# An LSTM after a low-rank mixer: the back edges of five engine loops announced at the loop's top

### What does this kernel compute?

```python
def step(carry, xz_t):                  # 1024 times, each after the other
    prev_h, prev_c = carry              # 8 x 512 each
    z = xz_t + prev_h @ Wh              # Wh: 512 x 2048
    ai, af, ao, ag = jnp.split(z, 4, axis=1)
    next_c = sigmoid(af) * prev_c + sigmoid(ai) * tanh(ag)
    next_h = sigmoid(ao) * jnp.tanh(next_c)
    return (next_h, next_c), next_h
# xz = (x + mixer(x)) @ Wx + b
```

### What was edited?

```diff
@@ -761,7 +761,7 @@
                     mix(1, s)
                 pe.wait_ge(state_ok, 7)
 
-                with pe.Fori(0, NBLK) as n:
+                with nc.Fori(0, NBLK, engines=bass.OrderedEngineSet([pe.engine]), hint_back_edge=True) as n:
                     for s in range(TB):
                         t = n * TB + s
                         par = s & 1
```

More of the change, by code:

```diff
@@ L611, in _ @@
                     sp.sem_inc(y_free[tt], 1)
-                with sp.Fori(0, NBLK) as n:
+                with nc.Fori(0, NBLK, engines=bass.OrderedEngineSet([sp.engine]), hint_back_edge=True) as n:
                     store_y(n, 0)
@@ L649, in _ @@
                 pool.sem_inc(hs_ok, 2)
-                with pool.Fori(0, NBLK) as n:
+                with nc.Fori(0, NBLK, engines=bass.OrderedEngineSet([pool.engine]), hint_back_edge=True) as n:
                     for s in range(TB):
@@ L827, in _ @@
                         take_projection(0, s // KC)
-                with act.Fori(0, NBLK) as n:
+                with nc.Fori(0, NBLK, engines=bass.OrderedEngineSet([act.engine]), hint_back_edge=True) as n:
                     for s in range(TB):
@@ L936, in _ @@
                 nc.vector.tensor_tensor(xz[:, :, :, 0], xz[:, :, :, 0], h0_z[:], ALU.add).then_inc(h0_in, 1)
-                with dve.Fori(0, NBLK) as n:
+                with nc.Fori(0, NBLK, engines=bass.OrderedEngineSet([dve.engine]), hint_back_edge=True) as n:
                     for s in range(TB):
```

### What did one profiled run look like?

How to read it: one execution, slowest core, us unless ns; L and a number is a source line. 1 busy time by engine, 2 the same in 40 slices (tenths; PEclk the granted TensorE clock), 3 DMA queues, 4 the chain that set the end, 5 groups by cost and what they waited for, 6 DMA issues and landing times.

```text
span 4657.2 us, 189581 instructions
## 1 busy us (share of the span) xinstructions
PE 4121.3 (88%) x74209; PEld 2855.2 (61%) x74209; DVE 3071.5 (66%) x16731; ACT 2017.2 (43%) x8239; POOL 411.5 (9%) x1373
## 2 busy tenths in 40 slices
PE   4898888898888889888889888889988888988888
PEld 2566666666666666666666666666666666666665
DVE  3276666676666667666667666667666666766666
ACT  0144444444444444444444444444444444444444
POOL 0000000000000000000000000000000000000001
PEclk8999999999999999999999999999999999999999
DMA  9200000000000000000000000000000000000000
GB/s 303 105 10 12 12 5 12 12 12 10 12 12 6 12 12 9 12 12 5 12 12 11 11 12 8 10 12 12 10 12 12 5 12 12 9 12 12 5 12 16
DMA packets 41507, 95.17 MB, mean 20 GB/s; under 512 B 12024, under 2 KB 12024, under 8 KB 39456
## 3 DMA queue, kind: packets, MB, share of 16 engines
q1 hardware_dynamic: 37200, 77.16, 5.6%
q0 software_dynamic: 608, 4.26, 0.4%
q10 hardware_dynamic: 2672, 0.08, 0.0%
HBM read 64.09 MB, written 17.30 MB: 17 GB/s over the span
## 4 chain that ended last, share of the span: by engine, by line
DVE 50%; PE 31%; issue 8%; ACT 7%; DVEq 1%; POOL 0%; POOLq 0%
PE bank L749 26%; DVE zt L877 17%; DVE u L882 7%; ACT tc L851 7%; DVE parts L893 6%; DVE h_st L908 5%; DVE z L887 5%; DVE h_st L916 4%; DVE gt L900 3%; PE bank L731 3%; DVE hc L909 3%; DVEq L876 1%; PE bank L704 1%; PE bank L674 1%; PE bank L682 0%
## 5 line engine op out<-in xcount | busy, mean ns | idle before, releaser
L749 PE MATMUL bank<-wh_hi,h_st 128*16 128x256 f16 x32768 | 1951.4, 276 | 346.7 <-DVE h_st L916 255.8
L749 PE MATMUL bank<-wh_lo,h_st 128*16 128x256 f16 x32768 | 1942.2, 275 | 0.0
L877 DVE STREAM_TRANSPOSE zt<-bank 128x256 f32<-128x256 f32 x2048 | 914.4, 446 | 896.6 <-PE bank L749 896.3
L749 PEld LDWEIGHTS bank<-wh_hi,h_st 128*16 128x16 f16 x32768 | 816.9, 90 | 1073.2 <-DVE h_st L916 992.0
L731 PE MATMUL bank<-arena,wx_l 128*128 (+1 forms) x4224 | 1213.7, 410 | 106.0 <-issue 103.8
L845 ACT ACTIVATE gt<-z 128x64 f32<-128x64 f32 x2048 | 524.7, 256 | 1796.3 <-DVE z L887 1796.3
L731 PEld LDWEIGHTS bank<-arena,wx_l 128*128 128x128 f32 x4224 | 727.6, 191 | 394.4 <-issue 331.4
L749 PEld LDWEIGHTS bank<-wh_lo,h_st 128*16 128x16 f16 x32768 | 816.3, 90 | 64.4
L851 ACT ACTIVATE tc<-gt 128x16 f32<-128x16 f32 x2048 | 441.3, 215 | 462.2 <-DVE gt L900 462.2
L908 DVE TENSOR_TENSOR h_st<-os,tc 128x16 f16<-128x16 f32 x2048 | 360.1, 176 | 398.7 <-ACT tc L851 288.3
L642 POOL COPY arena<-hc 128x32 f32 x1024 | 246.0, 240 | 4011.7 <-DVE hc L909 4011.7
(11 more groups left out here) (109 smaller groups left out, 1601.1 us busy)
## 6 DMA issues: line engine op xcount, KB each, us to landing
arena<-in_L_cond_W_dram SPq DMA_DIRECT2D x16, 2048.0 KB, 18.2
arena<-in_x_dram SPq DMA_DIRECT2D x288, 64.0 KB, 1.9
out_dram<-arena SPq DMA_DIRECT2D x264, 64.0 KB, 1.6
arena<-in_L_cond_Wh_dram SPq DMA_DIRECT2D x4, 1024.0 KB, 20.3
arena<-in_L_cond_Wx_dram POOLq DMA_DIRECT2D x4, 1024.0 KB, 20.8
arena<-in_L_cond_W_dram SPq DMA_DIRECT2D x1, 1024.0 KB, 5.8
arena<-in_L_cond_base_up_dram SPq DMA_DIRECT2D x1, 1024.0 KB, 9.0
based<-in_L_cond_base_down_dram SPq DMA_DIRECT2D x4, 256.0 KB, 17.6
```

The costliest lines, as they stand in the source:

```text
L749: mm = nc.tensor.matmul(z_bank[n_half][32 * q:32 * q + 2 * NB, 0:256], h_st[:, parity, kb, :], wh_v[part][:, kb, :, q, 64 * n_half:64 * n_ ...
L877: nc.vector.transpose(zt[half][:].rearrange("p a b -> p (a b)"), z_bank[half][:, 0:256]).then_inc(zt_ok[half], 1)
```

### What were the times without the change?

| | us |
|---|---|
| median of 3 executions | 4660.21 (4656.77 to 4660.38) |
| span of the profiled execution | 4657.2 |
| TensorE matmul busy | 4121.3 (88%) |
| VectorE busy | 3071.5 (66%) |
| ScalarE busy | 2017.2 (43%) |
| GpSimd busy | 411.5 (9%) |

### What happened to the run time?

New time over old: 0.972, so faster.

| | before | after |
|---|---|---|
| median, us | 4660.3 (4656.77 to 4664.08, 4 runs) | 4528.53 (4527.49 to 4533.06, 4 runs) |
| span of the profiled execution, us | 4657.2 | 4531.3 |
| mean granted clock of TensorE | 0.979 | 0.994 |
| TensorE matmul busy, us | 4121.3 | 4067.1 |
| VectorE busy, us | 3071.5 | 3071.2 |

The ratio is 0.972, with a 95% interval from 0.9707 to 0.9734. The kernel is 131.8 us faster, 4.25 us for each of the 31 taken back edges. The forecast of 4548 us had the direction right, but the time lies just under its range.

A forecast was written before the change was run, and what follows sets the result against it. Each recurrence step was taken as one closed loop over TensorE, VectorE and ScalarE, with TensorE's back-edge fetch on the path. Removing 3.85 us less 0.25 us, 3.6 us x 31 = 112 us, gave 4548 us, 8 in 10 between 4530 and 4580.

The forecast's parts named there:

- TensorE's idles, 3.35 us each, are that fetch: Before line 731: 31 TensorE gaps, 103.8 us together, read as fetching the loop's first instructions after each back edge.
- VectorE's and ScalarE's stalls lie beside TensorE's: At the back edge: only TensorE's gap is on the path; ScalarE's 31 gaps, 82.2 us, and VectorE's run alongside.
- the size of a full removal: Step after the back edge: 8.05 us against an ordinary 4.20 us, so removal is worth 3.85 us an edge.
- the slower clock: Step after the back edge: granted clock down to 0.79 within its 8.05 us.
- The remainder of 0.25 us an edge: At each back edge: allowance for what the branch still costs, estimated from 227.6 us over 994 ordinary idles.
- TensorE had no slack in step 0: After the edge: projection 1.13 us plus transposes 0.85 us end just when half of h is ready; branch cost counts fully.
- The other side: Every pass: announced lines displace those next in sequence, a second fetch of 3.25 us, 4761 us; slower given 0.04.

### Why the direction was right and the range too high

**The main cause.** TensorE stalled 3.57 us (the median) in each of the 31 jumps from the end of a pass back to its top, the taken back edges, and the clock fell to half in 30 stretches behind them; I read the stalls as the fetch of the first instructions of the 32-step body. Announced at the top of the pass, the branch takes 0.37 us, and the kernel 4528.53 us instead of 4660.3. In the kernel before, one instruction packet of 16.4 KB lands during each of these stalls, and the next matmul starts 1.85 to 1.97 us behind it in all 31. With the announcement left out on TensorE alone nothing of the gain remained (4657.35 against 4657.6 us), and with it given only 0.2 us before the branch neither (4660.08 against 4660.88 us, the branch at 3.41 us). The number of packets fits a fetch too: the queue of the 16.4 KB packets has 30 fewer, 613 in every kernel in which TensorE announced its branch at the top, against 643 and 645 where it did not or did so only at the end. The 217 packets fewer on the other queue do not belong to TensorE: they were saved with TensorE alone left out too.

**The reading that TensorE's idles, 3.35 us each, are that fetch: right, as far as the times of the packets show it.** They are gone, each ended 1.85 to 1.97 us behind the landing of a packet, and the other steps are the same to 0.01 us at the median.

**The reading that VectorE's and ScalarE's stalls lie beside TensorE's: right for the kernel before, and only for it.** Announcing the jump on all engines but TensorE gained nothing (4657.35 against 4657.6 us). But the gain needed all three: with TensorE alone 4607.7 us, with VectorE too 4578.62 us, with ScalarE too 4530.67 us. That is about 50, 29 and 48 us, in this order (the last of them on another chip, whose kernel before took 4660.88 us and not 4657.6). Here the stalls of 3.57, 2.86 and 2.54 us that ran side by side showed as one, and each became the price when the longer one was gone.

**The step that failed: the size of a full removal.** The prediction took what a removal is worth from one back edge, whose step (from VectorE's first transpose to the same transpose of the next step) had 8.05 us against 4.20 us of an ordinary one, so 3.85 us. Over all 31 edges that step takes 8.68 us in the mean, from 7.77 to 9.52, and the one I used is the fourth shortest of the 31. 31 x (8.68 - 8.05) = 20 us, and 4548 - 20 = 4528 us is what was measured. That it agrees to the microsecond is in part luck, as the start and the end of the program moved by some us too. The variation is mostly the clock; the pause itself varied by 0.6 us. The single edge with no half clock had 7.78 us; the others had stretches of about 3.4 to 6.8 us at half the clock (0.5 in the records against 1.0), and their steps took up to 9.5 us. From the end of the pause to the next transpose it took 4.02 us there and 4.83 us in the mean of all 31: 31 x 0.81 = 25 us of the gain is the clock, and the other 107 us of 132 the pause itself. The prediction named the slower clock but counted its cost as the chosen edge had it. That the clock falls with TensorE's idling, and without a long branch too, was shown by a wait of 3.30 us for h in place of the stall: with all five back edges announced and a branch of 0.37 us the kernel took 4657.46 us, and from the end of the wait to the next transpose again 4.83 us in the mean. The split in 107 and 25 us rests on a single undisturbed edge and is good to a few us.

**The remainder of 0.25 us an edge: right in size by luck, wrong in source.** 4.42 - 4.17 = 0.25 us was left, as the prediction had allowed. But its 0.25 us was taken from the ordinary idles before line 731, which no branch makes (and the 227.6 us for these came of a matmul row taken from a weight-load row, whose idle at an edge is longer, 3.53 against 3.25 us at the edge used; 0.22 us each is nearer than 0.23). And it was argued that TensorE had no slack in step 0, so that the branch's own cost would count in full. In that sum the transposes stood at 0.85 us from an edge at half clock; at full clock the four take 0.60 us, and in the changed kernel TensorE waits 0.27 us for h behind them. The branch's 0.37 us is hidden there. What is left comes later, in the middle of the matmuls of h with Wh. The chain of the changed kernel at a 4.72 us edge:

```profile
1034.76 0.61 PE bank L749 x16
1035.37 0.60 issue
1035.97 0.27 PE bank L749
```

TensorE runs 16 of them, is then idle for 0.60 us with nothing that it waits for, and goes on. One instruction packet starts on q8, the queue of the 16.4 KB packets, about 0.85 us after the transpose that opens the edge's step. In the eight edges in which it has landed within 1.85 us of that transpose, the step takes 4.17 to 4.18 us; in the 23 in which it lands after 1.93 us or later, 4.41 to 4.72 us. I read this as the fetch of what follows the announced target. This rests on the records alone: no run changed it, and it is not shown.

**The other side, a second stall of 3.25 us in every pass from displaced instructions: did not come in the passes, but something like it came once behind the loop.** In a pass, the 0.25 us above is the most that there can be of it. After the last pass TensorE runs eight transposes for the remaining output. In the kernel before they follow each other with an idle of 0.59 us; in the changed kernel one waits longer:

```profile
4521.28 0.47 PE L741 MATMUL bank<-ident,arena 128*128 128x128 f32 x1 [0.59 <-POOL arena L631]
4525.80 0.47 PE L741 MATMUL bank<-ident,arena 128*128 128x128 f32 x1 [4.05 <-issue]
```

A packet on q8, of which the kernel before has none at this place, lands 1.36 us before TensorE goes on (at 4524.44 us, worked out from the trace). Such an idle, 1.3 to 3.5 us longer than the ordinary one, stands in the traces of all five kernels in which TensorE announces its branch at the top of the pass, and in none of the three others. So the announcement costs once what the prediction feared in every pass: it is given in the last pass too, where the jump isn't taken. That it displaced the instructions behind the loop is the likely reading; no run left it out of the last pass alone.

### What carries over to other kernels?

Look at the branch records of each engine before unrolling a body further or merging loops: a taken branch of microseconds on an engine with hundreds of instructions a pass (here 2.5 to 3.6 us at 371, 594 and 2357 records, 0.2 us at 64 and 173) is worth announcing at the top of the pass, on all the long-bodied engines at once: 131.8 of 4660.3 us in this case. Here it cost 1.3 to 3.5 us once behind the loop, so a loop of few passes has less to gain. Size a recurring stall by its mean over all its occurrences and with the clock that follows it, never by one window. A pause of about 3.3 us on TensorE cost a quarter more than its length here (4.83 instead of 4.02 us to the next transpose), with the branch at 3564 ns and, waiting for data, with the branch at 366 ns.

### What was not expected of the hardware?

The edges of the kernel before fall in groups by the half-clock time in them: with none the edge takes 7.8 us, with 3.4 us of it 7.85 to 8.55 us, with 5.9 to 6.8 us 8.97 to 9.52 us. From the end of the pause to the next transpose these are 4.0, 4.3 to 4.7 and 5.3 us. An idle of 3.1 to 3.7 us between two matmuls at the same place of the program has three prices.

VectorE and ScalarE stalled for less than TensorE (2.86 and 2.54 against 3.57 us). The queue on which their announcements saved packets moves packets of about 8.2 KB (3.15 MB in 384), TensorE's of about 16.4 KB (10.53 MB in 643). That the smaller packet is the reason was not tried.

The announcement did not only move the fetches but lowered their number, seven packets fewer an edge on the queue of small packets: 217 with all announced and with all but TensorE (167 left), none with TensorE alone (384 again), 61 with TensorE and VectorE (323). What the unannounced jump fetches in excess was not looked into.
